# Narrow TensorE operands padded with zeros to the whole array in a fused audio tower (tokens, attention, mixture of experts)

## The chip, the cores and the metric

One Trainium2 chip, all 8 cores. Each core computes 4 of the 32 batch elements and exchanges nothing with the others. The metric is the device time in microseconds of the slowest core, as the median of several executions.

## The reference

The input `x` is (32, 1024, 48) in float32. The reference makes tokens out of it, adds an attention over them, and adds a mixture of experts:

```python
# tokens: 128 patches of 8 samples each, 128 features, one marker token ahead of them
z = einsum('btpc,ocp->bto', patches_of(x * chan_w + chan_b), conv_w) + sinusoid
h = concatenate([marker, z], axis=1)                     # (32, 129, 128)
# attention: 8 heads of 16, rotary tables, softmax over 129 keys
h = h + attention(layernorm(h)) @ out_w.T + out_b
# experts: 8 of them, 128 -> 128 -> 128, the best two of each token
xf = layernorm(h)
logits = xf @ Wg + bg
w = softmax(top_2(logits))
y = gelu(xf @ W1[e] + b1[e]) @ W2[e] + b2[e]             # for every e
h = h + sum of w[e] * y[e] over the two best e
```

All eight experts are computed for every token here; a gate that is zero except for the best two weighs them.

## The kernel before

**Tiles.** A core has 4 x 128 patch tokens, tiles 0 to 3, with the tokens on the 128 partitions. The marker token of each of the 4 batch elements is a tile of its own, `MT` = 4, with only `NB` = 4 rows. The expert stage has two groups (`GROUPS`): group 0 is tiles 0 and 1, group 1 is the marker tile and tiles 2 and 3 (`tiles_of`). Everything is float32; the profile shows each product and each transpose of a 128-row float32 operand in passes, a weight load (`PEld`) and a matmul (`PE`) for each pass, and two passes for a product.

**Order.** Each engine's program is written out by hand, with semaphores between the engines. TensorE's order sets the order of the rest. Ahead of the experts it does the embedding, the attention of the four batch elements (scores, transposed probabilities, weighted values, output projection), the marker's own attention, and the transposes of the second normalized input. `marker_out` (L1231) is the marker's output projection, with the 4-column operand `attT_m` as weights.

**Experts.** For expert number `n` = 0 to 15, group and expert `e` (`expert_out`, L1271), TensorE does the main products (`main_products`: in group 0 tile 0, in group 1 the marker tile and tile 2), then the hidden product of expert `n + 2` (`hidden`, L1259, one product of 256 or 260 columns), then the side product (`side_product`: tile 1 or 3). All products of L1279 use the gelu's output `hid` as weights, 128 columns of it for a patch tile and 4 for the marker tile, and stream `w2_sb`. ScalarE does the gelu of each expert (L505) and copies the side product out, times the gate (L514), and GpSimd adds the copy to `h` (L430). VectorE adds the main products times the gate (L910). The last product, expert 15, has the order marker, side, tile 2.

**Gates.** `transpose_x2` (L1236) transposes the normalized input, `gate_logits` (L1248) multiplies it with the gate matrix (8 columns), and VectorE sorts, takes the best two and writes `gate` (L815 to L882), a tile of 8 columns per token tile. For the bias, `transpose_gates` (L1340) turns the gates of a group into `gateT` (16 rows in group 0, 24 in group 1), and `bias_of` (L1334, products at L1338) multiplies it with a block matrix of `b2`. It is used four times: `second_bias` for the main tiles of each group and `side_bias` for the side tile of each. The second group's transposes stand behind expert 4's main products (L1313), its logits behind expert 5's (L1315).

**GpSimd.** At the start it clears operands, ends with `v_head` (L354), and then waits for the first layer norm's variances (`first_root`, L382), of which it takes the inverse roots; all of the attention follows from these.

Of the kernel before, what the change touches and what calls it, by code (L numbers as in the profile page):

```python
# [17 lines left out]
P = 128  # L18
# [16 lines left out]
MT = NB  # L35
# [28 lines left out]
def audio_tower_kernel(nc, xt, convw, early, main, wqkv, wo, w1, w2, b2bd, out):  # L64
    ctx = ExitStack()
    with ctx:
# [65 lines left out]
        attT_m = sb("attT_m", [P, NB])  # L132
# [4 lines left out]
        x2T = sb("x2T", [P, NB * TOKENS + NB])  # L137
# [7 lines left out]
        gate = sb("gate", [P, TILES, EXPERTS])  # L145
        gateT = sb("gateT", [P, GROUPS, P])
        side_y = sb("side_y", [P, 2, HID])
        hid = sb("hid", [P, HID_BUFS, GT + NB])
# [10 lines left out]
        pool_set = sem("pool_set")  # L159
# [80 lines left out]
        def v_rows(b):  # L240

            at = b * HEADS * HID
            return v_head[:, at:at + HEADS * VSTEP].rearrange("p (i c) -> p i c", c=VSTEP)[:, :, 0:HD]

# [76 lines left out]
        def _(pool):  # L321
# [32 lines left out]
            pool.memset(v_head[:, half:], 0.0).then_inc(pool_set, 1)  # L354

# [77 lines left out]
        def _(act):  # L433
# [83 lines left out]
            def side(g, e):  # L517
                if e == 0:
                    act.wait_ge(gate_done, g + 1)
                if e == BIAS_STEP[g]:  # L520
                    take_side(g * SIDE_STEPS + BIAS_STEP[g], 1.0)
                take_side(side_step(g * EXPERTS + e), gate[:, side_tile(g), e:e + 1])
# [75 lines left out]
        def _(dve):  # L598
# [165 lines left out]
            def second_norm(t):  # L764
                dve.wait_ge(rstd2_done, SECOND.index(t) + 1)
                normalize(1, x2, t, NB if t == MT else P).then_inc(x2_done, 1)
# [23 lines left out]
            def marker_heads():  # L790

                dve.wait_ge(m_step, 3)
                link(v.tensor_tensor(m_sel[:, :, :],
                                     bank(MARKER_V_BANK)[:, 0:P].rearrange("p (b c) -> p b c", c=MROW)[:, :, 0:HEADS],
                                     const("headmask").rearrange("p (a i) -> p a i", a=1)
                                     .to_broadcast([P, NB, HEADS]), ALU.mult))
                v.tensor_reduce(attT_m[:, :], m_sel[:, :, :], AX.X, ALU.add).then_inc(m_att, 1)
# [81 lines left out]
            def add_shares(g, given_at):  # L879
                need(given_at)  # L880
                t = tile_slice(g)
                v.tensor_tensor(gate[:, t, :], pick[:, 0, t], pick[:, 1, t], ALU.add).then_inc(gate_done, 1)  # L882

            def take_gateT(g):
                n = EXPERTS * len(tiles_of(g))
                dve.wait_ge(gateT_ready, g + 1)
                v.tensor_copy(gateT[0:n, g, :], bank(GATE_BANK[g])[0:n, 0:P]).then_inc(gateT_taken, 1)
# [10 lines left out]
            def add_y(g, e):  # L898
                n = g * EXPERTS + e
                if e == 0:  # L900
                    dve.wait_ge(gate_done, g + 1)
                else:

                    dve.wait_ge(y_taken, main_sums(n))
                    if e == BIAS_AFTER[g] + 1:
                        dve.wait_ge(b2_taken, g + 1)
                for k, (t, rows) in enumerate(main_tiles(g)):

                    dve.wait_ge(y_ready, main_sums(n) + k + 1 if n == LAST else main_sums(n + 1))
                    v.scalar_tensor_tensor(out=h[0:rows, t, :], in0=main_of(n, t, rows), scalar=gate[0:rows, t, e:e + 1],  # L910
                                           in1=h[0:rows, t, :], op0=ALU.mult, op1=ALU.add).then_inc(y_taken, 1)
# [155 lines left out]
        def _(pe):  # L1067
# [163 lines left out]
            def marker_out():  # L1231
                pe.wait_ge(m_att, 1)
                pe.wait_ge(pT_taken[1], NB)
                mm(bank(MARKER_BANK)[0:NB, 0:HID], attT_m[:, :], wo_sb[:, :], start=True, stop=True).then_inc(m_step, 1)

            def transpose_x2(g):  # L1236
# [6 lines left out]
                for t, rows in tiles_of(g):  # L1243
                    i = t - g * GB
                    ins = nc.tensor.transpose(bank(X2_BANK[g])[:, i * P:i * P + rows], x2[0:rows, t, :], ident[0:rows, 0:rows])
                ins.then_inc(x2T_ready, 1)

            def gate_logits(g):  # L1248
# [4 lines left out]
                for t, rows in tiles_of(g):  # L1253
                    i = t - g * GB
                    ins = mm(bank(LOGITS_BANK[g])[0:rows, LOGITS_AT[g] + i * EXPERTS:LOGITS_AT[g] + (i + 1) * EXPERTS],  # L1255
                             x2T[:, at + i * P:at + i * P + rows], const("wg"), start=True, stop=True)
# [14 lines left out]
            def expert_out(n):  # L1271
# [5 lines left out]
                def product(dst, t, rows):  # L1277
                    i = t - g * GB
                    return mm(dst, hid[:, n % HID_BUFS, i * P:i * P + rows], w2_sb[:, e, :], start=True, stop=True)  # L1279

                def main_products(tiles):
# [7 lines left out]
                    for t, rows in tiles:  # L1289
                        product(main_of(n, t, rows), t, rows).then_inc(y_ready, 1)  # L1290

                def side_product():
# [4 lines left out]
                    product(bank(SIDE_BANK[k % 2])[:, 0:HID], side_tile(g), P).then_inc(side_ready, 1)  # L1297
# [36 lines left out]
            def bias_of(g, dst, tiles):  # L1334
                pe.wait_ge(b2_in, 16)
                pe.wait_ge(gateT_taken, g + 1)
                k = EXPERTS * len(tiles_of(g))
                return mm(dst, gateT[0:k, g, :], b2_sb[0:k, tiles, :], start=True, stop=True)  # L1338

            def transpose_gates(g):  # L1340
# [3 lines left out]
                else:  # L1344
                    pe.wait_ge(logits_taken, GROUPS)
                n = EXPERTS * len(tiles_of(g))
                at = g * GB
                nc.tensor.transpose(bank(GATE_BANK[g])[0:n, 0:P],
                                    gate[:, at:at + len(tiles_of(g)), :].rearrange("p t e -> p (t e)"),
                                    ident).then_inc(gateT_ready, 1)  # L1350
# [152 lines left out]
```

## Time and profile before

| What | Value |
|---|---|
| Time, median of 3 runs | 78.01 us (77.18 to 78.24) |
| Time of the profiled execution | 76.63 us |
| Its span on the slowest core (core 4) | 74.4 us |
| Its spans on all cores | 72.8 to 74.4 us |
| TensorE busy | 68.3 us, 92% of the span |
| VectorE, ScalarE, GpSimd busy | 53.1, 37.8 and 29.8 us |

The times are those of the whole launch on the device; the span goes from the first to the last instruction of one core. The profile counts an instruction as busy from its start to its end, and the ends of matmuls are modelled, so a busy TensorE isn't one that works at its peak: the distance from one pass to the next tells more. "PE" is the matmul passes, "PEld" the weight loads that run beside them. In a shape such as 128*4 the first number is the rows of the array that the weights fill and the second the columns.

### The profile page before, as it was taken

What the parts mean: (1) busy time and instruction counts of PE and PEld (TensorE: products, weight loads), DVE (VectorE), ACT (ScalarE), POOL (GpSimd) and SP (SyncE); (2) the same over time, 40 slices, a digit from 0 to 9 for tenths busy, and PEclk for the clock granted to TensorE, in tenths of its full rate; (3) what the DMA queues carried; (4) which work ended last, traced back from release to release, by engine and by line L of the source; (5) the groups of instructions that cost most, each with busy time, mean ns of one, the idle gap of its engine ahead of it and who ended that gap; (6) DMA issues with size and microseconds to landing.
All of it is one profiled execution on the core that took longest, in us unless ns stands there. A gap on an engine that the chain in (4) does not pass through costs nothing.

```text
span 74.4 us, 1531 instructions; the slowest of 8 cores (72.8 to 74.4 us)
## 1 busy us (share of the span) xinstructions
PE 68.3 (92%) x429; PEld 56.6 (76%) x429; DVE 53.1 (71%) x202; ACT 37.8 (51%) x140; POOL 29.8 (40%) x61
## 2 busy tenths in 40 slices
PE   5976999989997899999999999999999999999930
PEld 2354999977995589999899999799886967676620
DVE  3935996076889988999899968879755795353540
ACT  6133720025246956968967932056745765335520
POOL 6624688006089650892002020024804442414340
PEclk9999999999999999999999999999999999999999
DMA  0989999995100000000000000000000002000002
GB/s 8 230 179 220 253 307 318 316 300 205 52 14 0 0 4 0 0 4 0 0 9 0 0 0 0 0 0 0 4 9 0 0 0 71 0 0 0 0 1 71
DMA packets 3295, 4.79 MB, mean 64 GB/s; under 512 B 340, under 2 KB 2776, under 8 KB 3288
## 3 DMA queue, kind: packets, MB, share of 16 engines
q1 hardware_dynamic: 3288, 4.71, 22.8%
q8 instruction: 3, 0.05, 0.3%
q14 instruction: 4, 0.03, 0.2%
HBM read 4.44 MB, written 0.26 MB: 63 GB/s over the span
## 4 chain that ended last, share of the span: by engine, by line
PE 77%; DMA 7%; DVE 7%; SPq 2%; issue 2%; ACT 1%; POOLq 1%; POOL 1%; DVEq 0%
PE banks L1279 15%; PE banks L1268 10%; PE banks L1195 10%; PE banks L1085 9%; PE banks L1157 8%; DMA conv_sb<-convw 7%; PE banks L1168 5%; PE banks L1096 3%; PE banks L1136 3%; PE banks L1338 3%; PE banks L1255 2%; DVE rope_a L690 2%; DVE rope_b L690 1%; PE banks L1198 1%; PE banks L1211 1%
## 5 line engine op out<-in xcount | busy, mean ns | idle before, releaser
L330 POOL TENSOR_TENSOR rstd<-var_eps,power 128x1 f32<-128x1 f32 (+1 forms) x10 | 5.5, 553 | 22.9 <-DVE var_eps L815 15.1
L1279 PE MATMUL banks<-w_sb,hid 128*128 128x128 f32 (+1 forms) x80 | 14.5, 288 | 0.0
L1279 PEld LDWEIGHTS banks<-w_sb,hid 128*128 128x128 f32 (+1 forms) x80 | 10.9, 168 | 4.1 <-issue 2.0
L430 POOL TENSOR_TENSOR h<-h,side_y 128x128 f32<-128x128 f32 x18 | 8.2, 455 | 12.1 <-ACT side_y L514 11.8
L472 ACT ACTIVATE probs<-banks,low 128x129 f32<-128x129 f32 x32 | 11.5, 380 | 2.5 <-DVE low L712 2.3
L910 DVE SCALAR_TENSOR_TENSOR h<-banks,gate,h 128x128 f32<-128x128 f32 (+1 forms) x24 | 7.6, 337 | 5.8 <-PE banks L1279 5.6
L505 ACT ACTIVATE hid<-banks,main_sb 128x256 f32<-128x256 f32 (+1 forms) x16 | 7.6, 476 | 7.8 <-PE banks L1268 7.5
L1085 PEld LDWEIGHTS banks<-conv_sb,early_sb 128*128 128x128 f32 x42 | 8.6, 311 | 2.2 <-DMA conv_sb<-convw 1.8
L1085 PE MATMUL banks<-conv_sb,early_sb 128*128 128x128 f32 x42 | 9.2, 405 | 1.2 <-DMA conv_sb<-convw 1.2
L1268 PE MATMUL banks<-x2T,w_sb 128*128 128x256 f32 (+1 forms) x32 | 9.8, 387 | 0.0
L1157 PE MATMUL banks<-k_pair,q_pad 128*128 128x258 f32 x32 | 9.7, 384 | 0.0
L1195 PE MATMUL banks<-probsT,v_head 128*128 128x128 f32 x64 | 9.5, 275 | 0.0
L1195 PEld LDWEIGHTS banks<-probsT,v_head 128*128 128x128 f32 x64 | 8.7, 191 | 0.6 <-issue 0.2
L712 DVE TENSOR_REDUCE low<-banks 128x2 f32<-128x258 f32 x16 | 6.6, 419 | 0.7 <-PE banks L1157 0.6
L472 ACT ACTIVATION_READ_ACCUMULATOR probs<-banks,low 128x1 f32 x32 | 6.9, 215 | 0.0
L649 DVE SCALAR_TENSOR_TENSOR weff<-conv_sb,early_sb,weff 128x128 f32<-128x128 f32 x14 | 4.9, 413 | 2.2 <-DMA conv_sb<-convw 2.2
L514 ACT ACTIVATE side_y<-banks,gate 128x128 f32<-128x128 f32 x16 | 5.8, 364 | 1.1 <-PE banks L1279 0.8
L1168 PE MATMUL banks<-main_sb,probs 128*128 128x128 f32 x32 | 6.2, 274 | 0.0
L721 DVE COPY probsT<-banks 128x512 f32<-128x512 f32 x8 | 5.4, 680 | 0.0
L1136 PE MATMUL banks<-xnT,wqkv_sb 128*128 128x128 f32 (+1 forms) x24 | 4.8, 321 | 0.3 <-DVE obias L949 0.3
L1157 PEld LDWEIGHTS banks<-k_pair,q_pad 128*128 128x128 f32 x32 | 4.9, 190 | 0.1
L1073 PE MATMUL banks<-const-bfloat16-1.0 128*128 128x512 bf16 x10 | 4.2, 576 | 0.8 <-PEq L1497 0.8
(136 smaller groups left out, 117.3 us busy)
## 6 DMA issues: line engine op xcount, KB each, us to landing
conv_sb<-convw SPq DMA_DIRECT2D x8, 192.0 KB, 5.5
w_sb<-w SPq DMA_DIRECT2D x2, 512.0 KB, 10.0
x_sb<-xt SPq DMA_DIRECT2D x4, 192.0 KB, 7.6
wqkv_sb<-wqkv SPq DMA_DIRECT2D x1, 320.0 KB, 8.2
main_sb<-main SPq DMA_DIRECT2D x1, 279.5 KB, 6.9
out<-h SPq DMA_DIRECT2D x2, 128.0 KB
b_sb<-b2bd SPq DMA_DIRECT2D x1, 192.0 KB, 10.1
early_sb<-early SPq DMA_DIRECT2D x1, 152.0 KB, 2.3
```

The source lines that it names most:

```text
L430: pool.tensor_tensor(h[:, t, :], h[:, t, :], side_y[:, k % 2, :], ALU.add).then_inc(side_added, 1)
L472: ins = nc.scalar.activation(probs[:, s, i, :], bank(r)[:, e * KEYS:(e + 1) * KEYS], ACT.Exp, bias=low[:, s, i:i + 1], scale=-1.0, accum_o ...
L505: nc.scalar.activation(hid[:, n % HID_BUFS, 0:cols], bank(e % 2)[:, 0:cols], ACT.Gelu, bias=const("b1")[:, e:e + 1]).then_inc(gelu_done, 1)
L712: v.tensor_reduce(low[:, b % 2, 2 * r:2 * r + 2], bank(r)[:, 0:2 * KEYS].rearrange("p (e k) -> p e k", e=2), AX.X, ALU.min).then_inc(low_d ...
L910: v.scalar_tensor_tensor(out=h[0:rows, t, :], in0=main_of(n, t, rows), scalar=gate[0:rows, t, e:e + 1], in1=h[0:rows, t, :], op0=ALU.mult, ...
L1085: mm(bank(4)[:, 0:HID], c.to_broadcast([P, P]), conv_sb[:, d, j, :], start=(j == 0 and d == 0), stop=False)
L1136: mm(bank(PROJ_BANK[u][name])[:, 0:unit_size(u) * TOKENS], wqkv_sb[:, NAMES.index(name), :], xnT[:, unit_cols(u)], start=True, stop=True). ...
L1157: mm(bank(r)[:, 0:2 * KEYS], q_pad[:, b, r, :], k_pair[:, :, b, :], start=True, stop=True).then_inc(scored, 1)
L1168: ins = nc.tensor.transpose(bank(4 + n)[:, (at + e) * P:(at + e + 1) * P], probs[:, b % 2, 2 * r + e, 0:TOKENS], ident)
L1195: mm(bank(PV_BANK[b])[:, 0:TOKENS], v_matrix(b, i), probsT[:, s, i, :], start=(i == 0), stop=False)
L1268: mm(bank(e % 2)[:, 0:cols.stop - cols.start], w1_sb[:, e, :], x2T[:, cols], start=True, stop=True).then_inc(hid_ready, 1)
L1279: return mm(dst, hid[:, n % HID_BUFS, i * P:i * P + rows], w2_sb[:, e, :], start=True, stop=True)
```

## The change

Everywhere behind the attention of the patch tokens where TensorE took a narrow operand, it now takes one of 128 rows and 128 columns:

- The marker tile's expert products, its logits and its output projection load 128 columns of `hid`, `x2T` and `attT_m` as weights, of which all but 4 are zero; they write 128 rows, of which 4 are used.
- The transpose of the marker tile's normalized input takes all 128 rows of `x2` and not 4.
- `gate` has 128 columns per group, of which 16 or 24 hold gates (`gates`, `gate_of`). Its transpose gives 128 rows, VectorE copies all of them to `gateT`, and the bias products contract over 128 rows and not 16 or 24.
- GpSimd writes the zeros with five memsets behind the clearing of `v_head`. A new semaphore, `pads_set`, tells of them; VectorE and TensorE wait for it ahead of the first use.

The hidden products, the gelus and ScalarE's copies of `x2T` keep their 256 or 260 columns.

```diff
@@ -129,12 +129,12 @@
         pm_own = sb("pm_own", [P, P])
         pmT = sb("pmT", [P, P])
         m_sel = sb("m_sel", [P, NB, HEADS])
-        attT_m = sb("attT_m", [P, NB])
+        attT_m = sb("attT_m", [P, P])
 
         w1_sb = sb("w1_sb", [P, EXPERTS, HID])
         w2_sb = sb("w2_sb", [P, EXPERTS, HID])
         b2_sb = sb("b2_sb", [P, GB + 1, HID])
-        x2T = sb("x2T", [P, NB * TOKENS + NB])
+        x2T = sb("x2T", [P, NB * TOKENS + P])
         logits = sb("logits", [P, TILES, EXPERTS])
         sorted_logits = sb("sorted_logits", [P, TILES, EXPERTS])
         order = sb("order", [P, TILES, EXPERTS], U32)
@@ -142,10 +142,10 @@
         gap = sb("gap", [P, 2, TILES])
         share = sb("share", [P, 2, TILES])
         pick = sb("pick", [P, 2, TILES, EXPERTS])
-        gate = sb("gate", [P, TILES, EXPERTS])
+        gate = sb("gate", [P, GROUPS, P])
         gateT = sb("gateT", [P, GROUPS, P])
         side_y = sb("side_y", [P, 2, HID])
-        hid = sb("hid", [P, HID_BUFS, GT + NB])
+        hid = sb("hid", [P, HID_BUFS, GT + P])
 
         banks = ctx.enter_context(nc.psum_tensor("banks", [P, 8, 512], F32))
 
@@ -156,7 +156,7 @@
         w1_in, w2_in, b2_in = sem("w1_in"), sem("w2_in"), sem("b2_in")
         conv_in = [sem(f"conv_in{n}") for n in range(PER_CHAN)]
         x_in = [sem(f"x_in{b}") for b in range(NB)]
-        pool_set = sem("pool_set")
+        pool_set, pads_set = sem("pool_set"), sem("pads_set")
         dve_chain, act_chain, pool_chain = sem("dve_chain"), sem("act_chain"), sem("pool_chain")
         folded_done, cb_folded_done, cb_sum_done = sem("folded_done"), sem("cb_folded_done"), sem("cb_sum_done")
         bias_sum = sem("bias_sum")
@@ -242,6 +242,15 @@
             at = b * HEADS * HID
             return v_head[:, at:at + HEADS * VSTEP].rearrange("p (i c) -> p i c", c=VSTEP)[:, :, 0:HD]
 
+        def gates(g):
+
+            return gate[:, g, 0:len(tiles_of(g)) * EXPERTS].rearrange("p (t e) -> p t e", e=EXPERTS)
+
+        def gate_of(t, e, rows):
+            g = min(t // GB, GROUPS - 1)
+            at = (t - g * GB) * EXPERTS + e
+            return gate[0:rows, g, at:at + 1]
+
         def side_tile(g):
             return (g + 1) * GB - 1
 
@@ -352,6 +361,11 @@
                     pool.tensor_tensor(cb_sum[:, :], cb_folded[:, 0, :] if d == 1 else cb_sum[:, :],
                                        cb_folded[:, d, :], ALU.add).then_inc(cb_sum_done, 1)
             pool.memset(v_head[:, half:], 0.0).then_inc(pool_set, 1)
+            pool.memset(attT_m[:, :], 0.0)
+            pool.memset(gate[:, :, :], 0.0)
+            pool.memset(x2[:, MT, :], 0.0)
+            pool.memset(x2T[:, NB * TOKENS + NB:], 0.0)
+            pool.memset(hid[:, :, GT + NB:], 0.0).then_inc(pads_set, 1)
 
             def add_keys(u):
 
@@ -519,7 +533,7 @@
                     act.wait_ge(gate_done, g + 1)
                 if e == BIAS_STEP[g]:
                     take_side(g * SIDE_STEPS + BIAS_STEP[g], 1.0)
-                take_side(side_step(g * EXPERTS + e), gate[:, side_tile(g), e:e + 1])
+                take_side(side_step(g * EXPERTS + e), gate_of(side_tile(g), e, P))
 
 
             nc.scalar.activation(warm_act[:, :], one, ACT.Exp)
@@ -763,6 +777,8 @@
 
             def second_norm(t):
                 dve.wait_ge(rstd2_done, SECOND.index(t) + 1)
+                if t == MT:
+                    dve.wait_ge(pads_set, 1)
                 normalize(1, x2, t, NB if t == MT else P).then_inc(x2_done, 1)
 
             def marker_max():
@@ -794,7 +810,8 @@
                                      bank(MARKER_V_BANK)[:, 0:P].rearrange("p (b c) -> p b c", c=MROW)[:, :, 0:HEADS],
                                      const("headmask").rearrange("p (a i) -> p a i", a=1)
                                      .to_broadcast([P, NB, HEADS]), ALU.mult))
-                v.tensor_reduce(attT_m[:, :], m_sel[:, :, :], AX.X, ALU.add).then_inc(m_att, 1)
+                dve.wait_ge(pads_set, 1)
+                v.tensor_reduce(attT_m[:, 0:NB], m_sel[:, :, :], AX.X, ALU.add).then_inc(m_att, 1)
 
             def marker_residual():
                 dve.wait_ge(m_step, 4)
@@ -879,12 +896,12 @@
             def add_shares(g, given_at):
                 need(given_at)
                 t = tile_slice(g)
-                v.tensor_tensor(gate[:, t, :], pick[:, 0, t], pick[:, 1, t], ALU.add).then_inc(gate_done, 1)
+                dve.wait_ge(pads_set, 1)
+                v.tensor_tensor(gates(g), pick[:, 0, t], pick[:, 1, t], ALU.add).then_inc(gate_done, 1)
 
             def take_gateT(g):
-                n = EXPERTS * len(tiles_of(g))
                 dve.wait_ge(gateT_ready, g + 1)
-                v.tensor_copy(gateT[0:n, g, :], bank(GATE_BANK[g])[0:n, 0:P]).then_inc(gateT_taken, 1)
+                v.tensor_copy(gateT[:, g, :], bank(GATE_BANK[g])[:, 0:P]).then_inc(gateT_taken, 1)
 
             def add_b2(g, e):
 
@@ -907,7 +924,7 @@
                 for k, (t, rows) in enumerate(main_tiles(g)):
 
                     dve.wait_ge(y_ready, main_sums(n) + k + 1 if n == LAST else main_sums(n + 1))
-                    v.scalar_tensor_tensor(out=h[0:rows, t, :], in0=main_of(n, t, rows), scalar=gate[0:rows, t, e:e + 1],
+                    v.scalar_tensor_tensor(out=h[0:rows, t, :], in0=main_of(n, t, rows), scalar=gate_of(t, e, rows),
                                            in1=h[0:rows, t, :], op0=ALU.mult, op1=ALU.add).then_inc(y_taken, 1)
 
             embed(0)
@@ -1231,7 +1248,7 @@
             def marker_out():
                 pe.wait_ge(m_att, 1)
                 pe.wait_ge(pT_taken[1], NB)
-                mm(bank(MARKER_BANK)[0:NB, 0:HID], attT_m[:, :], wo_sb[:, :], start=True, stop=True).then_inc(m_step, 1)
+                mm(bank(MARKER_BANK)[:, 0:HID], attT_m[:, :], wo_sb[:, :], start=True, stop=True).then_inc(m_step, 1)
 
             def transpose_x2(g):
                 if g == 0:
@@ -1240,9 +1257,9 @@
                 else:
                     pe.wait_ge(x2_done, TILES)
                     pe.wait_ge(out_taken, NB)
-                for t, rows in tiles_of(g):
+                for t, _ in tiles_of(g):
                     i = t - g * GB
-                    ins = nc.tensor.transpose(bank(X2_BANK[g])[:, i * P:i * P + rows], x2[0:rows, t, :], ident[0:rows, 0:rows])
+                    ins = nc.tensor.transpose(bank(X2_BANK[g])[:, i * P:(i + 1) * P], x2[:, t, :], ident)
                 ins.then_inc(x2T_ready, 1)
 
             def gate_logits(g):
@@ -1250,10 +1267,11 @@
                 if g == 0:
                     pe.wait_ge(exp_done, PAIRS * NB)
                 at = cols_of(g).start
-                for t, rows in tiles_of(g):
+                pe.wait_ge(pads_set, 1)
+                for t, _ in tiles_of(g):
                     i = t - g * GB
-                    ins = mm(bank(LOGITS_BANK[g])[0:rows, LOGITS_AT[g] + i * EXPERTS:LOGITS_AT[g] + (i + 1) * EXPERTS],
-                             x2T[:, at + i * P:at + i * P + rows], const("wg"), start=True, stop=True)
+                    ins = mm(bank(LOGITS_BANK[g])[:, LOGITS_AT[g] + i * EXPERTS:LOGITS_AT[g] + (i + 1) * EXPERTS],
+                             x2T[:, at + i * P:at + (i + 1) * P], const("wg"), start=True, stop=True)
                 ins.then_inc(logits_ready, 1)
 
             def hidden(n):
@@ -1274,9 +1292,9 @@
                     pe.wait_ge(w2_in, 16)
                 pe.wait_ge(gelu_done, n + 1)
 
-                def product(dst, t, rows):
+                def product(dst, t):
                     i = t - g * GB
-                    return mm(dst, hid[:, n % HID_BUFS, i * P:i * P + rows], w2_sb[:, e, :], start=True, stop=True)
+                    return mm(dst, hid[:, n % HID_BUFS, i * P:(i + 1) * P], w2_sb[:, e, :], start=True, stop=True)
 
                 def main_products(tiles):
 
@@ -1286,15 +1304,15 @@
                         pe.wait_ge(m_done, 1)
                     else:
                         pe.wait_ge(y_taken, main_sums(n - 1))
-                    for t, rows in tiles:
-                        product(main_of(n, t, rows), t, rows).then_inc(y_ready, 1)
+                    for t, _ in tiles:
+                        product(main_of(n, t, P), t).then_inc(y_ready, 1)
 
                 def side_product():
                     if e == BIAS_STEP[g]:
                         side_bias(g)
                     k = side_step(n)
                     side_free(k)
-                    product(bank(SIDE_BANK[k % 2])[:, 0:HID], side_tile(g), P).then_inc(side_ready, 1)
+                    product(bank(SIDE_BANK[k % 2])[:, 0:HID], side_tile(g)).then_inc(side_ready, 1)
 
                 if n == LAST:
 
@@ -1334,8 +1352,7 @@
             def bias_of(g, dst, tiles):
                 pe.wait_ge(b2_in, 16)
                 pe.wait_ge(gateT_taken, g + 1)
-                k = EXPERTS * len(tiles_of(g))
-                return mm(dst, gateT[0:k, g, :], b2_sb[0:k, tiles, :], start=True, stop=True)
+                return mm(dst, gateT[:, g, :], b2_sb[:, tiles, :], start=True, stop=True)
 
             def transpose_gates(g):
                 pe.wait_ge(gate_done, g + 1)
@@ -1343,11 +1360,7 @@
                     pe.wait_ge(attT_done, NB)
                 else:
                     pe.wait_ge(logits_taken, GROUPS)
-                n = EXPERTS * len(tiles_of(g))
-                at = g * GB
-                nc.tensor.transpose(bank(GATE_BANK[g])[0:n, 0:P],
-                                    gate[:, at:at + len(tiles_of(g)), :].rearrange("p t e -> p (t e)"),
-                                    ident).then_inc(gateT_ready, 1)
+                nc.tensor.transpose(bank(GATE_BANK[g])[:, 0:P], gate[:, g, :], ident).then_inc(gateT_ready, 1)
 
             def second_bias(g):
                 if g == 1:
```

## Rows read from the trace of the kernel before

**Rows 1.** Spans and mean granted clock: the slowest core.
```profile
core 4: 74.4 us, clock 1.000
```
**Rows 2.** The page, part 1: busy us (share of span) and instructions.
```profile
PE 68.3 (92%) x429; PEld 56.6 (76%) x429; DVE 53.1 (71%) x202; ACT 37.8 (51%) x140; POOL 29.8 (40%) x61
```
**Rows 3.** Waits, 45 us to end: engine line <- releaser, total us, times, longest.
```profile
ACT hid L505 <- PE banks L1268: 7.5, 11, 1.3
DVE h L910 <- PE banks L1279: 5.6, 8, 1.4
...
PEld banks L1279 <- issue: 2.0, 9, 0.2
```
**Rows 4.** The page, part 5: costliest groups (busy us, mean ns), three of them.
```profile
L430 POOL TENSOR_TENSOR h<-h,side_y 128x128 f32<-128x128 f32 x18 | 8.2, 455 | 12.1 <-ACT side_y L514 11.8
...
L505 ACT ACTIVATE hid<-banks,main_sb 128x256 f32<-128x256 f32 (+1 forms) x16 | 7.6, 476 | 7.8 <-PE banks L1268 7.5
...
L514 ACT ACTIVATE side_y<-banks,gate 128x128 f32<-128x128 f32 x16 | 5.8, 364 | 1.1 <-PE banks L1279 0.8
```
**Rows 5.** Chain that ended last, by time: start us, us, what, passes.
```profile
45.42 0.27 PE banks L1245 x2
...
46.81 0.31 PE banks L1234 x2
47.12 0.54 PE banks L1255 x4
...
50.52 0.43 PE banks L1268 x2
...
53.70 0.41 PE banks L1338 x2
54.11 0.42 PE banks L1279 x2
54.53 0.52 PE banks L1245 x3
...
55.93 0.67 PE banks L1255 x6
...
57.54 0.64 PE banks L1279 x4
...
58.62 0.44 PE banks L1279 x4
...
59.51 0.95 PE banks L1279 x6
...
62.51 0.11 PE banks L1348
62.62 0.73 PE banks L1279 x4
...
64.02 0.62 PE banks L1338 x2
...
67.61 1.15 PE banks L1279 x6
```
**Rows 6.** Groups by shape, weight loads (array rows*columns; busy us, mean ns).
```profile
L1279 PEld LDWEIGHTS banks<-w_sb,hid 128*128 128x128 f32 x64 | 10.2, 190 | 2.9 <-issue 1.8
...
L1279 PEld LDWEIGHTS banks<-w_sb,hid 128*4 128x4 f32 x16 | 0.7, 84 | 1.3 <-ACT hid L505 0.3 <-issue 0.2
```
**Rows 7.** Timeline of VectorE from 53 us: start us, us, instruction, [idle before].
```profile
53.46 0.52 DVE L629 TENSOR_SCALAR x<-h,mean_var,rstd 128x128 f32<-128x128 f32 x1 [0.52 <-POOL rstd L330]
...
58.29 0.35 DVE L910 SCALAR_TENSOR_TENSOR h<-banks,gate,h 128x128 f32<-128x128 f32 x1 [0.34 <-PE banks L1279]
...
60.89 0.60 DVE L910 SCALAR_TENSOR_TENSOR h<-banks,gate,h 4x128 f32<-4x128 f32 x2
```
**Rows 8.** Timeline of GpSimd up to the first variance, same columns.
```profile
1.17 1.81 POOL L337 MEMSET v_head<- 128x2048 f32 x1
...
16.73 1.16 POOL L330 TENSOR_TENSOR rstd<-var_eps,power 128x1 f32<-128x1 f32 x2 [4.03 <-DVE var_eps L680]
```

## The prediction

> **What bounds the kernel now.** I read the spans of the cores first: core 4, the slowest, takes 74.4 us, at a mean granted clock of 1.000, the upper of the two levels, 2.4 GHz [rows 1]. Then the page: TensorE is busy for 92% of the span [rows 2]. Busy time alone doesn't say that TensorE is the bound, so the waits from 45 us to the end come next. ScalarE waits 7.5 us for the hidden products of L1268 and VectorE 5.6 us for the expert products of L1279, while the largest entry of TensorE's own is "issue", 2.0 us in 9 pieces, which lies ahead of weight loads: nobody lets it wait there, but it doesn't run through either [rows 3]. The other engines have room in this stage: per expert ScalarE does one gelu and one scaled copy, 0.48 + 0.36 = 0.84 us by their mean durations, and GpSimd one addition, 0.46 us [rows 4].
>
> The chain of waits then shows what the "issue" pieces are. A float32 product is two passes, so "x2" is one product. Four passes that use 128 rows and 128 columns of the array take 0.44 us, 0.11 each (0.1115 where I multiply it below). A piece of six passes takes 0.95 us, not 0.67, wherever two of the six are a marker product, whose weights are 4 columns wide [rows 5]. From the first of these pieces on, TensorE is on the chain without a break, up to the last products; behind them come a scaled copy on ScalarE, an addition on GpSimd and the store. So what a narrow product costs there is on the path in full.
>
> **The marker products of group 1.** They are 16 passes, eight experts by two [rows 6]. 0.95 - 6 x 0.1115 = 0.28 us of each expert's piece goes beyond the pace [rows 5]. After the change all six passes have the form of those at 0.11. Saved: 8 x 0.28 = 2.25 us.
>
> **The gate bias.** Weights of 16 or 24 rows become 128. The pass pair at 53.70 takes 0.41 instead of 0.22, the product pair behind it 0.42 instead of 0.22, and the three transposes behind that 0.52, where the first two full ones of the other group took 0.27 and one more at pace adds 0.11: together 0.19 + 0.20 + 0.14 = 0.53 us [rows 5]. The chain has two more pairs of L1338 at 0.41 (57.13 and 67.20). Behind the first of them, four passes take 0.64 instead of 0.45, so that one gives 0.19 + 0.19 = 0.38. Behind the second, six passes take 1.15, of which 0.28 is already counted, so 0.19 + 0.20 = 0.39. The bias of two tiles at once at 64.02 takes 0.62 where a full pair of 256 columns takes 0.43, so 0.19 [rows 5]. Sum of the bias: 0.53 + 0.38 + 0.39 + 0.19 = 1.49 us.
>
> **Marker output and logits of the first group.** 0.31 - 0.22 = 0.09 for the output product, 0.54 - 4 x 0.1115 = 0.09 for the logits behind it, so 0.18 us [rows 5]. The second group's logits take 0.67 us for six passes in the chain (at 55.93), which is the pace already, so padding the marker's there gives nothing; bounds 0 and 0.05 us either way. The gate transposes take 0.11 though they are 16 or 24 columns wide [rows 5]: I cost them at nothing too.
>
> Sum on TensorE: 2.25 + 1.49 + 0.18 = 3.92 us.
>
> **Wider weight loads.** A load of 4 columns lasts 84 ns, one of 128 columns 190 ns [rows 6]. Padding makes up to 22 loads longer, by 106 ns at most: 16 of the expert products, 2 each of marker output and logits, 2 of the gate transposes. I take 0, since the full-width passes keep their 0.11 pace with the same 190 ns loads, which therefore run beside the passes. The other end is all of it in the open, 22 x 106 ns = 2.3 us.
>
> The Trainium skill, "TensorE: Matmul & The Clock Gate", section "LDWEIGHTS (loading the stationary operand)", says that a load's time goes with its columns, about 0.83 ns each; the difference of the rows, 106 ns for 124 columns, agrees. Taken as time on the path it would turn the change into the slower rival below. The same skill's "TensorEngine Tiling (Array Packing)", section "Key Properties", says that switching the array between tile shapes drains it. Taken for every narrow product, it would charge the two gate transposes as well, two gaps of about 0.09 us each, and padding would save 0.4 us more, 73.8 us in all; the rows show the transposes at 0.11, without a gap, so the rows decide. For the other narrow products row and rule agree, by which the gaps are a matter of shape and not of waits.
>
> **What is late next.** Two waits may take some of it back. (a) The second transposes need the last normalized tile, which VectorE finishes at 53.46 + 0.52 = 53.98 us [rows 7]. In the chain they begin at 54.53; less the 0.39 us ahead of them and the 0.09 of their own first gap that is 54.05, counted on the old time scale. Both move earlier together by the 0.18 us of before, so they nearly meet, and I give back 0.06 us (bounds 0 and 0.15). (b) The products of the third expert of group 1 may be written only when VectorE has added the first's, which it ends at 60.89 + 0.60 = 61.49 us [rows 7]. TensorE starts them at 62.62 [rows 5] and will be about 1.7 us earlier (0.18 + 0.53 + 0.38 + two steps of 0.28 + the 0.09 of the first gap, less 0.06), near 60.9. VectorE's gate work starts with the logits, 0.7 us earlier, and loses the wait of 0.34 us for TensorE in its middle [rows 7], so it should end near 60.5. Cost 0; the other end, if that work doesn't move at all, is 61.49 plus a handover less 60.9, 0.7 us. After that a full step of group 1 takes 6 x 0.11 + 0.44 = 1.11 us on TensorE against 0.84 on ScalarE and 0.60 on VectorE (one pair of additions, [rows 7]), so TensorE stays the bound. Behind the last product GpSimd has two additions of 0.46 us close together; I give back 0.05 us.
>
> **The clearing on GpSimd.** Five memsets, 128 + 256 + 128 + 124 + 3 x 124 = 1008 columns. 2048 columns took 1.81 us, 0.88 ns each, so 0.9 us; with as much for the start of each as a whole small addition takes, 0.46 us [rows 4], it is 0.9 + 5 x 0.46 = 3.2. They stand behind the second clearing of the value matrices, where GpSimd then waits 4.03 us for the first variance [rows 8]. Between 0.9 and 3.2 us is hidden either way, so cost 0; without that cover it would be all of it, because that root leads to all the attention. The new waits on these memsets are tens of microseconds later than their end: at most 0.05 us each on VectorE, beside TensorE's work. Copying 128 instead of 16 or 24 partitions of the transposed gates costs what it did, since duration goes with the 128 elements of a partition.
>
> **Sum.** 3.92 - 0.06 - 0.05 = 3.8 us, from the profiled execution's span of 74.4 to 70.6, and of its time of 76.63 to 72.8. The median of the runs shown is 78.01, 1.4 above the profiled one, and I take the same 3.8 off it: 74.2 us.
>
> **Rivals.**
> 1. *Forecast*, 74.2, its own range 73.2 to 75.0: chance 0.79.
> 2. *Another engine takes over.* The gate work of VectorE doesn't move up (0.7 us), the transposes wait (0.15), and a scaled copy comes late at the end (0.36): 3.9 - 1.2 = 2.7, so 75.3; with one more addition of GpSimd behind it (0.46) 75.8. For it: the margin of (b) is only 0.4 us. Against: all these chains start from TensorE's results and so move with them. Chance 0.10.
> 3. *The change doesn't do what it says.* The gaps come from something that narrow products share with padded ones, such as the semaphore that each marker product raises or its other half of the bank. Then nothing is saved: 78.0. Against: the expert products of the first group raise the same semaphores and run at 0.11; the bias has 128-column weights and another bank, and shows the same gap. For: the gate transposes are narrow and show none, so narrow alone doesn't make a gap. Chance 0.07.
> 4. *Slower: the loads come onto the path.* As in 3 the gaps stay, and behind them a load can't start early, so each of 22 loads adds its 106 ns: 78.0 + 2.3 = 80.3. It decides from 71 ns per load on (1.56 us in all, 2%). Against: 190 ns loads hide behind passes at a 0.11 pace. It would speak for it that ahead of a product that follows a gap the load isn't early, as "issue" before weight loads shows. Chance 0.04.
>
> Some 2% of the time, 1.5 us, is what a measurement of this kernel can tell from no change. Cases 1 and 2 are faster by more than that: 0.89. Case 3 is the same, 0.07, case 4 slower, 0.04. The range reaches from the low end of case 1, a little wider since the runs before lie 1.1 us apart, to the worst of case 2: 73.0 to 75.8.
>
> **What would show it.** In the changed kernel's chain, pieces of six passes of the expert products at 0.67 us, steps of group 1 at 1.11 us, bias pairs at 0.22, no "issue" left ahead of the expert loads; the mean weight load at 190 ns in one form only. Cases 3 and 4 would show as 0.95 us pieces that stay or grow. Case 2 would show as a TensorE wait for VectorE's gate or additions near 60.5 us. The forecast is wrong if the first pass behind a marker product still comes 0.2 us after it, if the memsets outlast 16.7 us, or if the granted clock of the last 30 us falls from 1.00.

## The result and the profile after

The changed kernel takes 73.24 us (median of 4 runs, 72.46 to 73.70) where the kernel before takes 77.59 (4 runs, 77.08 to 78.24). The ratio is 0.9435, with a 95% interval of 0.938 to 0.9491, so 3.9 to 4.8 us less. The forecast was 74.2 us, in a range of 73.0 to 75.8, by 3.8 us less. The ratios here leave out executions in a slower state of the chip and the medians don't, and two kernels below had too few others for a ratio.

The spans of the cores of the changed kernel, the one that the page shows and core 4; core 4 before is in [rows 1]:

```profile
core 3: 71.9 us, clock 0.974
core 4: 69.8 us, clock 0.970
```

The granted clock is below 1.000 mostly in the first 24 us (0.80 from 18 to 24 us on core 3), which the change to TensorE doesn't touch; from 45 to 66 us it is 1.00 on every core of both kernels. To leave that out, and when a core's inputs arrive, I compare one stretch of every core, the **expert stage**: from the start of the third output projection to the end of the last expert product. Timeline of TensorE, core 4, before:

```profile
46.42 0.39 PE L1203 MATMUL banks<-wo_sb,attT 128*128 128x128 f32 x2
...
69.04 2.29 PE L1279 MATMUL banks<-w_sb,hid 128*128 128x128 f32 x14
```

And the same view and core of the changed kernel:

```profile
45.42 0.39 PE L1220 MATMUL banks<-wo_sb,attT 128*128 128x128 f32 x2
45.64 0.39 PE L1251 MATMUL banks<-wo_sb,attT_m 128*128 128x128 f32 x2
45.86 0.51 PE L1273 MATMUL banks<-main_sb,x2T 128*128 128x8 f32 x4
46.23 0.68 PE L1286 MATMUL banks<-x2T,w_sb 128*128 128x256 f32 x2
...
64.74 1.72 PE L1297 MATMUL banks<-w_sb,hid 128*128 128x128 f32 x14
```

The stage takes 69.04 + 2.29 - 46.42 = 24.91 us before and 64.74 + 1.72 - 45.42 = 21.04 after. The other seven cores have 24.91 or 24.92 before, and 21.03 or 21.04 after, but for one at 20.86. So 3.88 us are gone from it, within 0.01, where the prediction's sum less its first wait was 3.86. The last 14 passes alone fall from 2.29 to 1.72 us.

The chain of waits of the changed kernel, page's core, shows where (start us, us, what, passes):

```profile
48.00 0.22 PE banks L1251 x2
48.23 0.35 PE banks L1273 x4
...
54.63 0.48 DVE x L643
55.11 0.04 issue
55.16 0.55 PE banks L1262 x3
...
56.58 0.57 PE banks L1273 x6
...
57.91 0.45 PE banks L1297 x4
...
59.68 0.67 PE banks L1297 x6
...
62.12 0.11 PE banks L1363
62.23 0.45 PE banks L1297 x4
...
63.33 0.43 PE banks L1355 x2
...
65.98 0.67 PE banks L1297 x6
```

Line for line these answer to [rows 5]: 0.31 and 0.54 us for marker output and logits are 0.22 and 0.35, the six passes with a marker product are at 0.67 and not 0.95, the four behind the gate transpose at 0.45 and not 0.73, the bias of two tiles at 0.43 and not 0.62, and the piece of 1.15 at 0.67. The three transposes, 0.52 before and 0.55 now, can't be compared in this way. A piece of the chain is counted from the end of the pass before it, but here the chain comes from VectorE, so that the 0.55 us hold the whole first transpose. In a kernel without this wait (the root earlier, below) the piece is 0.34.

The weight loads by shape have one form left (compare [rows 6]), and no "issue" stands ahead of them any more:

```profile
L1297 PEld LDWEIGHTS banks<-w_sb,hid 128*128 128x128 f32 x80 | 11.6, 191 | 0.8
```

GpSimd's timeline shows the clearing (compare [rows 8]):

```profile
13.28 0.20 POOL L364 MEMSET attT_m<- 128x128 f32 x1
...
13.97 0.40 POOL L368 MEMSET hid<- 128x372 f32 x1
15.61 1.16 POOL L339 TENSOR_TENSOR rstd<-var_eps,power 128x1 f32<-128x1 f32 x2 [1.24 <-DVE var_eps L694]
```

It takes from 13.28 to 14.37, 1.1 us, and GpSimd still waits 1.24 us behind it.

Two things give back. GpSimd's additions at the end, before (core 4) and after (core 3):

```profile
70.86 0.45 POOL L430 TENSOR_TENSOR h<-h,side_y 128x128 f32<-128x128 f32 x1 [0.35 <-ACT side_y L514]
71.59 0.45 POOL L430 TENSOR_TENSOR h<-h,side_y 128x128 f32<-128x128 f32 x1 [0.28 <-ACT side_y L514]
```

```profile
67.94 1.64 POOL L444 TENSOR_TENSOR h<-h,side_y 128x128 f32<-128x128 f32 x3 [0.37 <-ACT side_y L528]
```

Before, the last additions each waited for ScalarE; after, three follow one another at 0.6 us, and the time from TensorE's last end to the span's end grows from 3.07 to 3.30 us (median of the cores of each). The other one is the wait ahead of the transposes, which has a section of its own below.

### The profile page after: what moved, and what is told of

It is laid out like the page before. It is cut to its first block, busy times and chain, and to the rows that moved or that the text cites. A ratio compares the mean times of both kernels' runs of the same rounds, so it can differ in the third digit from the quotient of the medians.

```text
span 71.9 us, 1541 instructions; the slowest of 8 cores (69.2 to 71.9 us)
## 1 busy us (share of the span) xinstructions
PE 63.8 (89%) x429; PEld 55.9 (78%) x429; DVE 53.2 (74%) x202; ACT 37.4 (52%) x140; POOL 30.7 (43%) x66
## 4 chain that ended last, share of the span: by engine, by line
PE 56%; DMA 13%; SPq 9%; DVE 9%; issue 4%; POOL 3%; ACT 2%; POOLq 1%; DVEq 0%; ACTq 0%
DMA x_sb<-xt 13%; PE banks L1212 10%; PE banks L1286 8%; PE banks L1297 8%; PE banks L1174 7%; PE banks L1185 5%; SPq L306 5%; PE banks L1153 3%; PE banks L1113 2%; POOL h L444 2%; DVE q_pad L720 2%; SPq L308 2%; DVE low L726 2%; DVE rope_b L704 2%; ACT side_y L528 2%
## 5 line engine op out<-in xcount | busy, mean ns | idle before, releaser
L1297 PEld LDWEIGHTS banks<-w_sb,hid 128*128 128x128 f32 x80 | 11.6, 191 | 0.8
L1297 PE MATMUL banks<-w_sb,hid 128*128 128x128 f32 x80 | 12.1, 275 | 0.0
L1102 PEld LDWEIGHTS banks<-conv_sb,early_sb 128*128 128x128 f32 x42 | 5.7, 216 | 3.0 <-DMA conv_sb<-convw 1.9
L1102 PE MATMUL banks<-conv_sb,early_sb 128*128 128x128 f32 x42 | 6.1, 309 | 1.8 <-DMA conv_sb<-convw 1.8
L1113 PE MATMUL banks<-weff,x_sb 128*128 128x128 f32 x24 | 4.5, 330 | 1.0 <-DMA x_sb<-xt 1.0
```

What stands on the lines that cost most here:

```text
L1102: mm(bank(4)[:, 0:HID], c.to_broadcast([P, P]), conv_sb[:, d, j, :], start=(j == 0 and d == 0), stop=False)
L1297: return mm(dst, hid[:, n % HID_BUFS, i * P:(i + 1) * P], w2_sb[:, e, :], start=True, stop=True)
```

## Experiments: the change in parts

Three kernels with one part each, and the whole again on the same chip. The kernel before took 77.16 us there (13 runs, 76.02 to 78.18).

**Marker products alone.**

```diff
 # from the changed kernel; bias, gate transposes, transposes of x2, logits, marker output narrow again
-                return mm(dst, gateT[:, g, :], b2_sb[:, tiles, :], start=True, stop=True)
+                k = EXPERTS * len(tiles_of(g))
+                return mm(dst, gateT[0:k, g, :], b2_sb[0:k, tiles, :], start=True, stop=True)
```

> Only the marker tile's expert products use 128 columns of weights; bias, gate transposes, logits and marker output stay narrow. Shape theory: eight pieces of six passes fall from 0.95 to 0.67 us, so 8 x 0.28 = 2.25 us less than before, about 75.3 against 77.6 us; the bias pairs stay at 0.41. Rival, that the gaps need several of the narrow operands at once: less than 1 us gained.

74.62 us (4 runs), ratio 0.9661 (0.9582 to 0.974). The stage is 22.83 to 22.85 us, so 2.07 us less than before. Its chain:

```profile
52.25 0.11 PE banks L1366
52.36 0.22 PE banks L1298 x2
...
61.04 0.67 PE banks L1298 x6
...
63.59 0.62 PE banks L1357 x2
64.21 0.64 PE banks L1298 x4
```

Seven of the eight marker products give 0.28 us. The one at 64.21 stands behind a narrow bias, and its piece falls only from 0.73 to 0.64, since the way out of the bias's shape still has to be paid: 2.25 - 0.19 = 2.06. So parts share their gaps where two narrow stretches touch. The gate transpose at 52.25 is 16 columns wide here and has wide passes on both sides: 0.11 us, no gap.

**Bias alone.**

```diff
 # from the changed kernel; marker products, transposes of x2, logits, marker output narrow again
-                    return mm(dst, hid[:, n % HID_BUFS, i * P:(i + 1) * P], w2_sb[:, e, :], start=True, stop=True)
+                    return mm(dst, hid[:, n % HID_BUFS, i * P:i * P + rows], w2_sb[:, e, :], start=True, stop=True)
```

> Only the gate transposes and the bias products use the whole array; all marker products stay narrow. Shape theory: 1.5 us less than before by the sum of the prediction, less a wait of about 0.2 us for the last normalized tile, so 1.2 to 1.5 us, near 76.2; the marker pieces stay at 0.95 us. Rival, that the bias gains only together with the marker: 0.5 us or less.

76.03 us (4 runs, no interval). The stage is 23.73 or 23.74 us on all cores, 1.17 less than before, and its chain has the marker's pieces as they were:

```profile
64.28 0.43 PE banks L1355 x2
64.72 0.73 PE banks L1297 x4
65.89 0.95 PE banks L1297 x6
```

1.17 is just short of the 1.2 to 1.5 that I expected; this kernel has the wait of about 0.3 us ahead of the second transposes too (1.49 - 0.3 = 1.19).

**Clearing and layout alone.**

```diff
 # from the changed kernel; all of TensorE's operands narrow again, memsets and waits kept
-                nc.tensor.transpose(bank(GATE_BANK[g])[:, 0:P], gate[:, g, :], ident).then_inc(gateT_ready, 1)
+                n = EXPERTS * len(tiles_of(g))
+                nc.tensor.transpose(bank(GATE_BANK[g])[0:n, 0:P], gate[:, g, 0:n], ident).then_inc(gateT_ready, 1)
```

> The five memsets, the wider buffers and the waits on them stay, every TensorE operand is narrow again as before. Theory: nothing of it is on the path, same time as before within 0.3 us (77.6). Rival, that the new layout or the clearing itself saves or costs something: a difference of 0.5 us or more, which would be the part of the gain of 4.4 us that the sum of 3.8 did not have.

76.84 us (11 runs), ratio 0.9923 (0.982 to 1.0027), the same. The stage is 24.91 or 24.92 us, the tail 3.0 to 3.1, both as before.

**The whole again.**

> The change as a whole once more, on the same chip as its parts. If the parts add up, its gain is that of marker products (2.25) plus bias (1.2 to 1.5) plus marker output and logits (0.2 to 0.4): 3.7 to 4.2 us. If parts hide each other, it is less than their sum; if it is more by 0.5 us, something else is at work.

72.59 us (4 runs), ratio 0.9403 (0.9328 to 0.9479), so 4.0 to 5.2 us less. The stage is 21.03 or 21.04. The parts give 2.07 + 1.17 = 3.24 of its 3.88 us. The remaining 0.64 are the marker's output and both logits, whose pieces fall by 0.29 and 0.10 us, 0.39 together, and gaps that only go when both neighbours are wide: 0.19 behind the bias of two tiles, as shown above, and some 0.06 that I haven't traced.

## Experiments: what the gap depends on

Each of these kernels ran once. What they show is read from the stage and the chain; their times, from one execution each, are weaker.

**Width of the marker's weights: 32, 64 and 96 columns.**

```diff
 # in the changed kernel, W = 32, 64 or 96
-                    for t, _ in tiles:
-                        product(main_of(n, t, P), t).then_inc(y_ready, 1)
+                    for t, rows in tiles:
+                        rows = W if t == MT else P
+                        product(main_of(n, t, rows), t, rows).then_inc(y_ready, 1)
```

> The changed kernel, but the marker tile's expert products load 32 columns of weights (28 of them zero). Theory: a gap is paid wherever the array goes from one shape to another, and 32 columns are another shape than 128, so the pieces of six passes are back at 0.95 us and the expert stage (start of the third output projection to end of the last product, 24.91 us before, 21.03 changed) takes about 23.2 us. Rival: the gap shrinks gradually with the width of the load, then about 0.88 us a piece.

> The same with 64 columns. Theory of shapes: 64 columns are still another shape than 128, so 0.95 us a piece and a stage of about 23.2 us. Rival of a gradual dependence on width: about 0.81 us a piece, a stage near 22.1.

> The same with 96 columns. Theory of shapes: more than 64 columns need the whole array, so 0.67 us a piece and a stage of 21.03 us, exactly as with 128. Rival of a gradual dependence on width: about 0.74 us a piece, a stage near 21.6.

The stages are 23.50 us (23.33 on one core), 23.71 and 21.00 (75.09, 75.13 and 73.64 us). One marker piece of each, from the chain with 32 columns:

```profile
58.81 0.98 PE banks L1297 x6
```

with 64 columns, and its loads by shape:

```profile
58.50 1.00 PE banks L1297 x6
```

```profile
L1297 PEld LDWEIGHTS banks<-w_sb,hid 128*64 128x64 f32 x16 | 1.5, 134 | 1.2 <-ACT hid L519 0.3 <-issue 0.2
```

and with 96:

```profile
59.64 0.66 PE banks L1297 x6
```

The gap is all there at 4, 32 and 64 columns and gone at 96, so it doesn't shrink gradually with the width; there is a boundary. The width has a part too, but with the other sign: below the boundary the piece grows with it, 0.95 us (4 columns), 0.98, 1.00, as the mean load grows from 84 ns to 134. The 0.05 us are what one of the two loads grew by, as if one lay in the open. Eight times 0.03 and 0.05 us are also why the stages lie above the 23.2 us that I had expected for both. The rival of the loads on the path fits a narrow stretch, by 0.05 us a product, and is wrong outside it.

**The marker product twice.**

```diff
 # in the kernel before
                     for t, rows in tiles:
+                        if t == MT:
+                            product(main_of(n, t, rows), t, rows)
                         product(main_of(n, t, rows), t, rows).then_inc(y_ready, 1)
```

> The kernel before with each of the marker tile's eight expert products issued twice in a row, 4 columns wide. Theory: the gaps belong to the two edges of a narrow stretch, not to each narrow product; the eight pieces grow by two passes at 0.11, from 0.95 to 1.17 us, and the stage from 24.91 to about 26.7. Rival, that each narrow product pays its own gaps: 1.45 us a piece and a stage near 28.9.

The stage is 26.66 or 26.67 us on every core, and the piece is 1.17:

```profile
60.63 1.17 PE banks L1279 x8
```

So one narrow product beside another costs its passes, 0.22 us, and no gap. The gap belongs to the edges of a narrow stretch. (79.56 us in one run, against 76.82 of the kernel before on that chip, so 1.0 us more than the 1.76 us of the stage explain. The slowest core has the tail of the others, 3.0 us, but starts the stage at 47.54 us, where the rest start it at 44.7 to 46.4; why, the run doesn't show.)

**Rows of the bias: 64 and 96.**

```diff
 # in the changed kernel, K = 64 or 96
-                return mm(dst, gateT[:, g, :], b2_sb[:, tiles, :], start=True, stop=True)
+                return mm(dst, gateT[0:K, g, :], b2_sb[0:K, tiles, :], start=True, stop=True)
```

> The changed kernel, but the four bias products contract over 64 rows and not 128. Theory of shapes, for rows as for columns: gaps on both sides and between the passes are back, 0.41 us for a pair of passes and about 1.3 us more for the expert stage than the 21.03 us of the change. Rival, that only the 16 or 24 rows before were too few, or that rows don't matter and the narrow gate transposes did: 0.22 us a pair and 21.03 us.

> The same with 96 rows. Theory of shapes: 96 rows need the whole array, 0.22 us a pair and a stage of 21.03 us. Rival of a gradual dependence on the rows: about 0.27 us a pair.

The stage is 22.27 us with 64 rows, 1.23 more than with 128, and 21.04 or 21.05 with 96. The chain with 64 rows:

```profile
62.54 0.63 PE banks L1355 x2
63.16 0.64 PE banks L1297 x4
...
65.35 0.42 PE banks L1355 x2
65.77 0.86 PE banks L1297 x6
```

and with 96, the pair of 65.35:

```profile
64.96 0.22 PE banks L1355 x2
```

With 64 rows these are the values of the kernel before (0.62 and 0.41), though the weights are as wide as any and the gate transposes stay padded. For rows, too, the boundary lies between 64 and 96. (The pieces that come back add up to about 1.5 us; the stage grows by only 1.23, since TensorE is then late enough not to wait ahead of the second transposes.)

## The wait ahead of the second transposes

VectorE in the changed kernel, page's core:

```profile
52.94 0.35 DVE L927 SCALAR_TENSOR_TENSOR h<-banks,gate,h 128x128 f32<-128x128 f32 x1 [0.16 <-issue]
...
53.29 0.60 DVE L643 TENSOR_SCALAR x<-h,mean_var,rstd 4x128 f32<-4x128 f32 x1
53.83 0.14 DVE L832 TENSOR_SCALAR var_eps<-mean_var 128x1 f32<-128x1 f32 x1
...
54.63 0.47 DVE L643 TENSOR_SCALAR x<-h,mean_var,rstd 128x128 f32<-128x128 f32 x1 [0.21 <-POOL rstd L339]
```

and the marker tile's normalization in the kernel before, same view:

```profile
52.12 0.31 DVE L629 TENSOR_SCALAR x<-h,mean_var,rstd 4x128 f32<-4x128 f32 x1
```

It takes 0.60 us now and 0.31 before, and stands between the last tile's mean and its variance. GpSimd's timeline has a side addition at the same time:

```profile
53.37 0.45 POOL L444 TENSOR_TENSOR h<-h,side_y 128x128 f32<-128x128 f32 x1 [0.20 <-ACT side_y L528]
54.04 0.55 POOL L339 TENSOR_TENSOR rstd<-var_eps,power 128x1 f32<-128x1 f32 x1 [0.22 <-DVE var_eps L832]
```

Before, that addition began at 52.46, after the normalization's end. The kernel with clearing and waits alone shows the same 0.16 us of "issue" and the same stretched normalization, 0.61 us, at no cost there, since TensorE is later. So the 0.16 us don't come from the wide operands. They come from the clearing, the new layout or one of the new waits; which of these, no run shows.

One core of the changed kernel, core 1, escaped: its stage is the one of 20.86 us. Its rows of VectorE and of GpSimd:

```profile
51.81 0.30 DVE L643 TENSOR_SCALAR x<-h,mean_var,rstd 4x128 f32<-4x128 f32 x1
```

```profile
51.89 0.53 POOL L444 TENSOR_TENSOR h<-h,side_y 128x128 f32<-128x128 f32 x1 [0.20 <-ACT side_y L528]
52.39 0.55 POOL L339 TENSOR_TENSOR rstd<-var_eps,power 128x1 f32<-128x1 f32 x1
```

The two operations meet in the same order and at the same distance, 0.08 us, but here the addition is the longer one (0.53 for 0.45 us) and the normalization takes its 0.30. The program is the same on all cores, so this core shows what the stretched normalization costs: 0.17 or 0.18 us of the stage.

**The root earlier on GpSimd, and the last side product first.** If the collision is the cause, taking the addition from that place must help.

```diff
 # root_early, in the changed kernel
-                if k == 2:
+                if k == 1:
                     second_root(TILES - 1)
 # root_last, that and
-                    main_products(main_tiles(g)[:1])
                     side_product()
+                    main_products(main_tiles(g)[:1])
                     main_products(main_tiles(g)[1:])
```

> The changed kernel with GpSimd's last inverse root (for the last patch tile's second norm) behind one side addition and not two. Theory: the wait of about 0.2 us that TensorE has ahead of the second transposes comes from this root's place in GpSimd's order; with it gone the stage takes 20.8 instead of 21.03 us. Rival, that the variance itself is late: no change. The time falls by 0.2 us at most, 72.4 where the change has 72.6.

> As the one before, and the last expert's side product ahead of its two main products. Theory: the tail behind the last product (3.28 us in the changed kernel, 3.05 before) is GpSimd's chain of three additions, 0.6 us apart, that begins with expert 13's side product; moving the last side product earlier doesn't shorten that chain, so at most 0.1 us. Rival, that the last side product itself is what is late: 0.2 us less tail. Together with the root 0.2 to 0.4 us off the change.

With the root early the stage is 20.72 to 20.74 us on every core, 0.31 less than the change, 0.1 more than expected. VectorE, core 0:

```profile
52.57 0.30 DVE L643 TENSOR_SCALAR x<-h,mean_var,rstd 4x128 f32<-4x128 f32 x1
```

With no addition beside it the normalization is at 0.30 us again, and TensorE no longer waits: the three transposes are one piece of a chain that stays on TensorE,

```profile
54.28 0.34 PE banks L1262 x3
```

My expectation had named the root's place in GpSimd's order as the cause. In the page's core GpSimd waited for the variance, 0.22 us, so there the rival of the late variance is right about what was late, and the order mattered through what ran beside VectorE. In core 1 the variance is in time, and the root starts right behind the addition, without a wait: the place in the order then costs the last 0.13 us, 20.86 against 20.73. The 0.31 us are thus about 0.18 of stretched normalization and 0.13 of the order. That VectorE and GpSimd slow each other in such a pair is what these profiles agree on; which resource they share, none of them shows.

With the last side product first too, the stage is 21.00 us and the tail 3.04 on core 0: together 24.04, against 24.32 (21.03 + 3.29) for the change and 24.01 (20.73 + 3.28) for the root alone. The product order moves 0.27 us from the tail to the stage and gains nothing, as GpSimd's chain of three additions starts where it did.

In time neither can be told from the change: 73.29 us (4 runs, 71.73 to 75.32) and 72.97 us (ratio 0.9506, 0.9393 to 0.9619). The 0.3 us of the root are shown in the stage alone.

## Why the prediction was right, and where its terms were off

**TensorE's sum.** Predicted 3.92 us; with the wait taken away (the root early) the stage is 24.91 - 20.73 = 4.18 us shorter. The terms for the marker products (0.28 each) and for the bias pairs came out to the hundredth in the chain; the three transposes fell to 0.34 and not 0.38. The pieces then add up to 2.25 + 1.49 + 0.04 + 0.29 + 0.10 = 4.17. That the gaps are a matter of the operand's shape, weighed against "the gaps stay" (rival 3) and "the loads come onto the path" (rival 4), is shown by the boundary between 64 and 96 and by the doubled product. What the array does at such an edge, and why a narrow gate transpose is spared, no run shows.

**Marker output and logits: mis-sized.** The first was 0.18 us in the prediction and is 1.10 - 0.81 = 0.29 in the stage's timeline (third output projection to the hidden product); the chain has 0.22 + 0.35 where it had 0.31 + 0.54. For the second group's logits I held 0.67 us for six passes to be the pace, with at most 0.05 to gain; they take 0.57 now. Passes that stream 8 columns have a faster pace than 0.11, 0.35 us for four and 0.57 for six, which the gaps hid in the rows before.

**The wait (a): mis-sized.** Predicted 0.06 us, bounds 0 and 0.15; measured about 0.3, the amount by which the stage shrinks when the root is early. The step that failed is "both move earlier together": counted from the third output projection, VectorE starts the last normalization at 7.04 us before (53.46 - 46.42) and at 7.01 in the change (54.63 - 47.62), so it hardly moved. I had kept VectorE's durations fixed while its neighbours moved, and had said that the new waits cost at most 0.05 us each beside TensorE's work. VectorE shows 0.16 us of "issue" that it didn't have, and the normalization behind it then runs beside an addition of GpSimd and takes 0.3 us more. This miss (0.25 us) and the ones on TensorE's side (0.21 and 0.04 us) cancel, so that 3.86 predicted and 3.88 measured agree by luck in part.

**The wait (b).** The third expert's products of group 1 didn't wait: the chain has 0.45 us at 62.23 with TensorE before and after it. Rival 2's main part (0.7 us) didn't come.

**The tail: mis-sized.** 0.05 predicted, 0.23 measured, by the chain of three additions.

**The clearing.** 1.1 us, inside the bounds 0.9 and 3.2, and hidden. The cover was thinner than I said: 4.03 us was that of core 4 alone. The other cores of the kernel before show 2.0 to 2.9 us at that place, and with the clearing 1.0 to 2.0 are left. At the upper bound of 3.2 us it would have been late on those seven; a cover has to be read on all cores.

**The total.** Of the 1.0 us between the forecast and the result, 0.4 is the value that I started from, 78.01 and not 77.59. Stage and tail give 3.88 - 0.23 = 3.65 us. The device times of the two comparisons say 3.9 to 4.8 and 4.0 to 5.2. The attention part, from the first transposes to the stage, takes 28.5 us on most cores in both kernels. What is left, 0.3 us or more, must lie ahead of the first transposes, whose start varies from 16.3 to 18.4 us between the cores of these two kernels, or outside the spans. The kernel with clearing alone has a median 0.3 us below the kernel before, but its interval reaches from 0.2 us slower to 1.4 faster, so it neither shows nor excludes it. It stays open.

## What to carry to other kernels

Look at the distance between passes, not at the busy share: here a TensorE at 92% lost 0.28 us at every product of 4 columns. Where a narrow operand stands between wide ones and the padding can be zeros written once, pad it: 96 and 128 rows or columns ran at the wide pace here, 64 didn't. Else put narrow products next to one another, since the gap is paid per stretch. And when a stage gets faster, check which operations of VectorE now run beside GpSimd, and read a cover on all cores.

## What the runs showed of the hardware that was not expected

- The boundary lies between 64 and 96 columns and between 64 and 96 rows: 1.00 against 0.66 us a piece, 0.42 against 0.22 a pair.
- Below that boundary a piece of six passes is longer with a wider load: 0.95, 0.98, 1.00 us for 4, 32, 64 columns.
- A transpose with 16 or 24 columns has no gap on either side (0.11 us in the chain of the kernel with wide marker products, as in the one before), though its load is as narrow.
- A [4 x 128] normalization on VectorE took 0.60 us beside an addition on GpSimd and 0.30 without. In one core the same meeting went the other way: 0.30 us for the normalization, 0.53 and not 0.45 for the addition.
- Four passes whose stream is 8 columns wide take 0.35 us, and not the 0.45 of 128 columns.
